# A graph layer and a routed feed-forward layer on one core: rows in a ring of 12 groups, scatters and stores placed tile by tile, and one power of 12 columns a group

### What does this kernel compute?

```python
def _layernorm(x, axis=-1, eps=1e-05):
    m = jnp.mean(x, axis=axis, keepdims=True)
    v = jnp.var(x, axis=axis, keepdims=True)
    return (x - m) / jnp.sqrt(v + eps)

# first layer
degree = jnp.sum(adj_matrix, axis=-1)
d_inv_sqrt = jnp.power(degree, -0.5)
d_inv_sqrt = jnp.where(jnp.isinf(d_inv_sqrt), 0.0, d_inv_sqrt)
norm_adj = adj_matrix * d_inv_sqrt[:, :, None] * d_inv_sqrt[:, None, :]
transformed = jnp.einsum('bnf,of->bno', node_features, W) + b
x = x + relu(jnp.einsum('bnm,bmo->bno', norm_adj, transformed))    # node_features = layernorm(x)

# second layer, on xf = layernorm(x)
H = jax.nn.gelu(xf @ W1 + b1, approximate=False)                   # 128 -> 512
probs = jax.nn.softmax(H @ Wg + bg, axis=-1)                       # 8 experts
assign = jnp.argmax(probs, axis=-1)
for e in range(8):
    y = H @ Wd[e] + bd[e]                                          # 512 -> 128
    out = out + jnp.where((assign == e)[:, None], probs[:, e:e + 1] * y, 0.0)
x = x + out
```

### What does the change do?

- GpSimd raises all 12 columns in one instruction a pass, into `pow_out`. ScalarE copies four of them into `rows` (`rstd_copy`); VectorE normalizes from `pow_out`.
- `rows` and `index` are rings of 12 groups instead of 6. GpSimd scatters 10 tiles in three passes instead of 12; the 32 tiles left over are scattered during the join and the first quads of phase B, and the stores trail by some quads until they catch up (`scattered_by`, `stored_by`).
- VectorE takes `x`'s statistics for the next group between its degree sums and the use of the power, instead of ahead of the moments; the first layer's separate mean is gone.
- VectorE normalizes two of the four tiles of the first layer, and ScalarE two (`DVE_TILES`, 3 before).
- The first list covers 22 groups (20 quads) instead of 24 (22 quads); its steps are spread over the passes of VectorE, and those of the second list over four quads.
- The interleaved passes between the phases are replaced by one written-out `join` for TensorE, ScalarE and VectorE; the loops of phase A on GpSimd, ScalarE and VectorE, and of phase B on GpSimd and SyncE, are unrolled fully. The paced add ahead of each store quad is gone.

The diff, cut to its core:

```diff
-DVE_TILES = 3
+DVE_TILES = 2
 UA, UB = 6, 6
-EARLY_GROUPS = 24
+UR = 12
+EARLY_GROUPS = 22
 EARLY_QUADS = (EARLY_GROUPS * GT - E * (P - 1)) // GT
 LATE_QUADS = QUADS - EARLY_QUADS
 LIST_QUADS = max(EARLY_QUADS, LATE_QUADS)
+JOIN = GROUPS + 1
+STORE_LAG = 4
 
 
 class Step:
@@ -60,6 +64,19 @@
         self.fixed = isinstance(k, int)
 
 
+def scattered_by(c):
+
+    even = 10 * (min(c, JOIN - 1) - 3) // 3
+    joined = 5 * max(0, min(c - JOIN + 1, STORE_LAG))
+    return max(0, min(TILES - E, even + joined + max(0, c - JOIN + 1 - STORE_LAG)))
+
+
+def stored_by(q):
+
+    done = next(n for n in itertools.count() if scattered_by(JOIN + n) == TILES - E)
+    return max(0, min(TILES, T * q, T * (min(q, done) - STORE_LAG + 1) + (T + 1) * max(0, q - done)))
+
...
@@ -320,8 +328,8 @@
                 eng.dma_start(table[bass.ds(r, P)], filler[:]).then_inc(fill_in, 16)
 
         def table_written(eng, groups):
-            for s in range(UA):
-                eng.wait_ge(scattered[s], 16 * T * len(range(s, groups, UA)))
+            for s in range(UR):
+                eng.wait_ge(scattered[s], 16 * T * len(range(s, groups, UR)))
 
...
                     table_written(sp, EARLY_GROUPS)
                     for n in range(UB):
                         load_tiles(sp, Step(UB, 0, n), range(T))
 
-            def body_b(k, c):
-                if isinstance(k, int) and c == UB - 1:
+            phase_a(sp, body)
+            for n in range(UB, QUADS):
+                q = Step(UB, 0, n)
+                if n == EARLY_QUADS - 4:
                     fill(sp, range(E))
+                if n == EARLY_QUADS:
                     sp.wait_ge(listed, 2)
-                if isinstance(k, int) and c == B_LOOP - 1:
                     sp.wait_ge(fill_in, 16 * (1 + E))
                     table_written(sp, GROUPS)
-                q = quad(k, c + UB - 1)
-                if q and not (q.fixed and q.n < UB):
-
-                    sp.wait_ge(res_ok, T * (q.n - UB + 1))
-                    load_tiles(sp, q, range(T))
-
-            phase_a(sp, body)
-            both(body, body_b)
-            phase_b(sp, body_b)
+                sp.wait_ge(res_ok, T * (n - UB + 1))
+                load_tiles(sp, q, range(T))
 
...
@@ -414,67 +417,59 @@
                                pattern=[[1, P]], channel_multiplier=-1)
             pool.affine_select(out=upto[:], in_=upto[:], compare_op=ALU.is_ge, fill=0.0, base=0,
                                pattern=[[1, E], [-1, E]], channel_multiplier=0).then_inc(const_pool, 1)
-            def powers1(g):
-
-                pool.wait_ge(stat, g.n + 1)
-                after(pool, xhat_act, g.n)
-                after(pool, xhat_ok, g.n)
-                pool.tensor_tensor(pow_out[:], pow_in[:, T:3 * T], minus_half[:], ALU.pow).then_inc(pow1, 1)
-
-            def powers2(g):
-
-                pool.wait_ge(stat, g.n + 3)
-                pool.tensor_tensor(rows[:, g.slot, :, C_RSTD], pow_in[:, 0:T], minus_half[:, 0:T], ALU.pow
-                                   ).then_inc(pow2, 1)
-
-            def scatter(g):
-
-
-                pool.wait_ge(row_ok, g.n + 1)
-                after(pool, numbered, g.n)
-                if not (g.fixed and g.n == GROUPS - 1):
-                    pool.tensor_tensor(rows[:, (g.slot + 1) % UA, :, C_TOK], rows[:, g.slot, :, C_TOK],
-                                       group_tokens[:], ALU.add).then_inc(numbered, 1)
-                for t in range(T):
-                    pool.indirect_dma_start(table, bass.IndirectOffsetOnAxis(ap=index[:, g.slot, t:t + 1], axis=0),
-                                            rows[:, g.slot, t], None).then_inc(scattered[g.slot], 16)
-
-            def body(k, c):
-                if g := group(k, c + 1):
-                    powers1(g)
-                if g := group(k, c - 1):
-                    powers2(g)
-                if g := group(k, c - 4):
-                    scatter(g)
-                if isinstance(k, int) and c == 0:
+            def powers(c):
+
+                pool.wait_ge(stat, c + 2)
+                after(pool, xhat_act, min(c + 1, GROUPS))
+                after(pool, xhat_ok, min(c + 1, GROUPS))
+                after(pool, x2hat_ok, c - 1)
+                after(pool, rstd_in, c - 1)
+                pool.tensor_tensor(pow_out[:], pow_in[:], minus_half[:], ALU.pow).then_inc(power, 1)
+
+            def number(g):
+
+                s = g.n % UR
+                pool.wait_ge(scattered[s], 16 * T * (g.n // UR))
+                pool.tensor_tensor(rows[:, s, :, C_TOK], rows[:, s, :, C_TOK], ring_tokens[:], ALU.add
+                                   ).then_inc(numbered, 1)
+
+            def scatter(tile):
+
+                n, t = divmod(tile, T)
+                if t == 0:
+                    pool.wait_ge(row_ok, n + 1)
+                    after(pool, numbered, n - UR + 1)
+                    pool.wait_ge(rstd_in, n + 1)
+                pool.indirect_dma_start(table, bass.IndirectOffsetOnAxis(ap=index[:, n % UR, t:t + 1], axis=0),
+                                        rows[:, n % UR, t], None).then_inc(scattered[n % UR], 16)
+
+            for c in range(A_FIRST, JOIN):
+                powers(c)
+                for tile in range(scattered_by(c - 1), scattered_by(c)):
+                    scatter(tile)
+                if UR <= c + 1 < GROUPS:
+                    number(Step(UA, 0, c + 1))
+                if c == 0:
                     pool.wait_ge(ffn_in, 16 * 4)
                     pool.tensor_copy(wg_sb[:, :, 0:E], wg_in[:]).then_inc(const_pool, 1)
 
             last_token = pool.to_reg(TOKENS - 1)
 
-            def store(q):
-                if not q.fixed:
-                    pool.wait_ge(res_ok, T * (q.n + 1))
-
-                after(pool, paced, q.n)
-                pool.tensor_tensor(pace_out[:, q.slot:q.slot + 1], pace[:], pace[:], ALU.add).then_inc(paced, 1)
-                for t in range(T):
-                    if q.fixed:
-                        pool.wait_ge(res_ok, T * q.n + t + 1)
-
-                    pool.indirect_dma_start(
-                        out_rows, bass.IndirectOffsetOnAxis(
-                            ap=token[:, q.slot, t:t + 1], axis=0),
-                        result[:, q.slot, t], None, bounds_check=last_token, oob_is_err=False,
-                    ).then_inc(stored[q.slot], 16)
-
-            def body_b(k, c):
-                if q := quad(k, c - 1):
-                    store(q)
-
-            phase_a(pool, body)
-            both(body, body_b)
-            phase_b(pool, body_b)
+            def store(tile):
+                slot, t = tile // T % UB, tile % T
+                pool.wait_ge(res_ok, tile + 1)
+
+                pool.indirect_dma_start(
+                    out_rows, bass.IndirectOffsetOnAxis(ap=token[:, slot, t:t + 1], axis=0),
+                    result[:, slot, t], None, bounds_check=last_token, oob_is_err=False,
+                ).then_inc(stored[slot], 16)
+
+            for q in range(QUADS + 1):
+                for tile in range(scattered_by(JOIN + q - 1), scattered_by(JOIN + q)):
+                    scatter(tile)
+                for tile in range(stored_by(q - 1), stored_by(q)):
+                    store(tile)
+
             for s in range(UB):
                 pool.wait_ge(stored[s], 16 * T * len(range(s, QUADS, UB)))
...
                     linear(cur)
-                if isinstance(k, int) and c == JOIN:
-                    yhat_transposes(Step(UB, 0, 0))
                 if two:
                     hidden_chunk(two, 2)
                     hidden_chunk(two, 3)
-                if three and not (isinstance(k, int) and c >= JOIN):
+                if three:
                     ranks(three)
 
...
                 prev, cur, nxt = quad(k, c - 1), quad(k, c), quad(k, c + 1)
-                if isinstance(k, int) and c == 0:
-                    pe.wait_ge(listed, 1)
                 if isinstance(k, int) and c == B_LOOP - 1:
                     pe.wait_ge(listed, 2)
 
...
                     hidden_b(cur, 1)
-                three = group(k, c + JOIN - 3)
-                if isinstance(k, int) and three:
-                    ranks(three)
...
@@ -654,8 +642,29 @@
                 if prev:
                     expert(prev, 3, expert_column(pe, prev, 3))
 
+            def join(g30, g31, q0, q1):
+
+                x2_transposes(g31)
+                gate(g30)
+                logits(g30)
+                hidden_chunk(g31, 0)
+                hidden_chunk(g31, 1)
+                yhat_transposes(q0)
+                ranks(g30)
+                hidden_chunk(g31, 2)
+                hidden_chunk(g31, 3)
+                hidden_b(q0, 0)
+                yhat_transposes(q1)
+                gate(g31)
+                hidden_b(q0, 1)
+                logits(g31)
+                hidden_b(q0, 2)
+                hidden_b(q0, 3)
+                ranks(g31)
+
             phase_a(pe, body)
-            both(body, body_b)
```

(216 more changed lines are left out.)

96 lines of the change are left out of this document (52 added, 44 removed).

### What does the profiler show before the change?

The page is one execution under the profiler, slowest core; times in us unless marked ns, Lnnn a source line. Parts: engine busy times, 40 slices in busy tenths (PEclk is TensorE's granted clock), DMA queues, the critical chain, the costliest instruction groups (busy, mean ns, idle before and its releaser), DMA issues.

```text
span 534.0 us, 14762 instructions
## 1 busy us (share of the span) xinstructions
PE 485.8 (91%) x3329; PEld 395.7 (74%) x3330; DVE 434.7 (81%) x2015; ACT 329.9 (62%) x692; POOL 365.2 (68%) x419
## 2 busy tenths in 40 slices
PE   2599999999999999999787998999999999999992
PEld 2477676676776766766554897999999999999992
DVE  5889999999999999999865678777777777777762
ACT  1467877877877778778565555555555555555550
POOL 3236888888888888888844676466566566665664
PEclk9989999999999999999989999999999999999997
DMA  9923243233333233311134232333222232332110
GB/s 227 277 80 100 75 113 110 85 111 104 89 111 100 87 116 97 93 39 38 43 87 94 69 91 82 91 97 87 77 80 80 82 82 82 83 88 71 36 40 15
DMA packets 68978, 48.17 MB, mean 90 GB/s; under 512 B 9011, under 2 KB 64567, under 8 KB 68928
## 3 DMA queue, kind: packets, MB, share of 16 engines
q1 hardware_dynamic: 58976, 29.73, 22.5%
q0 software_dynamic: 8448, 17.52, 9.5%
q10 hardware_dynamic: 1504, 0.35, 0.3%
HBM read 29.42 MB, written 18.66 MB: 90 GB/s over the span
## 4 chain that ended last, share of the span: by engine, by line
PE 46%; POOL 28%; issue 15%; DVE 6%; ACT 2%; DMA 1%; DVEq 0%; POOLq 0%; SPq 0%; ACTq 0%
POOL table L439 15%; POOL pow_out L422 9%; PE ps_h L608 6%; PE ps_h L610 6%; PE ps_h L609 6%; PE ps_a L622 5%; PE ps_f L622 5%; PE ps_g L622 5%; PE ps_u L622 5%; PE ps_x L597 3%; POOL rows L427 2%; POOL rows L436 1%; ACT hidden L718 1%; PE ps_g L543 1%; PE ps_f L503 1%
## 5 line engine op out<-in xcount | busy, mean ns | idle before, releaser
L465 POOL DMA_INDIRECT out_dram<-result,token x136 | 135.1, 993 | 52.9 <-issue 28.2
L439 POOL DMA_INDIRECT table<-rows,index x128 | 130.5, 1020 | 37.7 <-issue 35.1
L759 ACT ACTIVATE hidden_q<-ps_h,b_col 128x512 f32<-128x512 f32 x136 | 93.4, 687 | 94.2 <-PE ps_h L610 94.2
L718 ACT ACTIVATE hidden<-ps_h,b_col 128x512 f32<-128x512 f32 x128 | 85.1, 696 | 37.9 <-PE ps_h L533 37.6
L422 POOL TENSOR_TENSOR pow_out<-pow_in,minus_half 128x8 f32<-128x8 f32 x32 | 53.4, 1670 | 30.4 <-DVE pow_in L899 29.8
L531 PE MATMUL ps_h<-x2hat_hi,w_hi 128*128 128x512 f32 x128 | 57.2, 447 | 10.6 <-issue 5.4
L608 PE MATMUL ps_h<-yhat_hi,w_hi 128*128 128x512 f32 x136 | 65.0, 478 | 1.5 <-issue 0.9
L503 PEld LDWEIGHTS ps_f<-adj_t,xhat 128*128 128x128 f32 x256 | 32.6, 199 | 33.0 <-issue 30.7
L610 PE MATMUL ps_h<-yhat_hi,w_lo 128*128 128x512 f32 x136 | 53.9, 396 | 0.0
L609 PE MATMUL ps_h<-yhat_lo,w_hi 128*128 128x512 f32 x136 | 53.5, 393 | 0.0
L532 PE MATMUL ps_h<-x2hat_lo,w_hi 128*128 128x512 f32 x128 | 51.5, 403 | 0.0
(11 more groups left out here) (140 smaller groups left out, 1170.9 us busy)
## 6 DMA issues: line engine op xcount, KB each, us to landing
rows_b<-table SPq DMA_DIRECT2D x136, 69.5 KB, 1.9
x_in<-in_x_dram SPq DMA_DIRECT2D x32, 256.0 KB, 3.2
adj_in<-in_adj_dram SPq DMA_DIRECT2D x32, 256.0 KB, 3.7
out_dram<-result,token POOLq DMA_INDIRECT x136, 2.3
wd_sb<-in_L_ffn_Wd_dram SPq DMA_DIRECT2D x4, 512.0 KB, 8.0
table<-rows,index POOLq DMA_INDIRECT x128, 2.6
table<-filler SPq DMA_DIRECT2D x9, 69.5 KB
bd_all<-in_L_ffn_bd_dram SPq DMA_DIRECT2D x1, 512.0 KB, 6.2
```

The lines of the kernel that those rows point to most:

```text
L439: pool.indirect_dma_start(table, bass.IndirectOffsetOnAxis(ap=index[:, g.slot, t:t + 1], axis=0), rows[:, g.slot, t], None).then_inc(scatt ...
L465: pool.indirect_dma_start(out_rows, bass.IndirectOffsetOnAxis(ap=token[:, q.slot, t:t + 1], axis=0), result[:, q.slot, t], None, bounds_ch ...
L718: act.activation(hidden[:, c], ps_h[c % 2][:], ACT.Gelu, bias=b1_col[:, c:c + 1]).then_inc(h_sb, 1)
L759: act.activation(hidden_q[:, q.slot2, c], ps_h[c % 2][:], ACT.Gelu, bias=b1_col[:, c:c + 1]).then_inc(bh_sb, 1)
```

### What were the times without the change?

| | before |
|---|---|
| time, median of 3 runs | 537.0 us (535.34 to 537.55) |
| time of the profiled execution | 535.9 us |
| its span | 534.0 us |
| PE (TensorE) busy | 485.8 us, 91% |
| DVE (VectorE) busy | 434.7 us, 81% |
| ACT (ScalarE) busy | 329.9 us, 62% |
| POOL (GpSimd) busy | 365.2 us, 68% |
| mean granted clock of TensorE | 0.983 |

### Did it help?

Slower: a run takes 2.6% more time than it did.

| | before | after |
|---|---|---|
| time, median | 537.23 us (4 runs) | 550.59 us (549.79 to 552.94, 4 runs) |
| ratio to before, 95% interval | | 1.0263 (1.0224 to 1.0303) |
| span of the profiled execution | 534.0 us | 548.1 us |
| PE busy | 485.8 us | 486.0 us |
| DVE busy | 434.7 us | 432.2 us |

The change made the kernel 2.6% slower. GpSimd has 18 us less to do, and TensorE as much as before; it waits more.

What follows compares the result with a forecast made beforehand. The prediction took GpSimd's late power to bound phase A before the change and TensorE after it, with TensorE holding phase B. Phase A, join and phase B summed as 537 - 12 - 4 + 0 = 521 us, range 512 to 531 us.

Steps and rivals of the forecast that it cites:

- The late power sets the pass, and GpSimd has no slack: Phase A before the change: GpSimd's work of about 8.1 us fills the 8.06 us pass; VectorE waits 0.43 us for the power.
- TensorE becomes the next limit, at 7.65 us a pass: Phase A after the change: TensorE bounds a pass at 7.65 to 7.7 us, 0.4 us less; minus 12 us over some 30 passes.
- The strongest way to the other side: Phase A: later power and ScalarE's extra work lengthen a pass by 0.25 us, join wins nothing; about 545 us, slower chance 0.06.
- Two thirds of a scatter less in a pass: Phase A, GpSimd: fewer scatters in each pass save 0.87 us of its work, leaving it about 6.9 us with the single power.
- The join takes back 4 us: Join between the phases: a written-out order and lists in small pieces may take back about 4 us.
- Phase B adds 0: Phase B: TensorE holds it at 60.00 of 60 us, and late scatters fit GpSimd's idle time, so 0 change.

### Why was the prediction wrong: three losses that its sum did not have?

The forecast was 521 us, 3% faster: 12 us less in phase A, 4 us less in the join, nothing in phase B. The kernel takes 550.6 us, 2.6% slower than before (ratio 1.0263, 1.0224 to 1.0303). Three separate parts of the change made it slower, against 7.0 us that its join won, and each was undone by itself in the changed kernel. The largest is the second tile of the first normalization that ScalarE took over: giving it back to VectorE took 10.9 us off (539.7 us). Ending the second list one quad earlier took 7.0 us off (543.6 us), and placing scatters and stores as before 6.0 us (544.6 us). The first two together gave 533.1 us, faster than before (0.9932, 0.9913 to 0.9951), so their gains add up. All three together were not run; if the third adds up too, they come to 526.7 us, an estimate from 550.6 - 10.9 - 7.0 - 6.0.

**"The late power sets the pass, and GpSimd has no slack": borne out.** Before the change GpSimd waited for another engine for only 0.3 us in twelve passes of 8.06 us, and VectorE waited 0.43 us a pass for the power. After it, VectorE's wait is 0.3 us in eleven passes, GpSimd idles 1.5 us a pass, and its power of 12 columns takes 2.30 us (estimated 2.35). These terms were sized well. VectorE's was not: of its 7.6 us of work a pass 7.1 us were to be left, and the trace has 54.43 / 60 x 8.29 = 7.5 us.

**"TensorE becomes the next limit, at 7.65 us a pass": wrong.** This is the step that failed first. A pass takes 8.29 us, and TensorE is busy in only 55.15 of 60 us. The prediction summed each engine's work and took the largest. What limits is a loop over three engines, each piece of which waits for the one before: VectorE's `rows` and statistics (2.5 us), GpSimd's power, with VectorE's `x` statistics beside it in nearly the same time (2.6 us), VectorE's shift (0.6 us), and then on ScalarE two `xhat` tiles, a copy, a hidden activation and `agg` (2.6 us), which VectorE's next `rows` needs: 8.3 us. ScalarE's total, 47.66 of 60 us, looks harmless; but its second tile lies inside this loop, while the tile taken off VectorE lay beside it, where VectorE now waits 0.66 us a pass. With that one tile back on VectorE the pass fell to 7.92 us, still not 7.65, with VectorE busy in 58.11 of 60 us; phase A then ended 0.8 us earlier than in the kernel before, where the forecast had 12 us. The power's length counts for little: with its first result 0.63 us earlier the pass fell by 0.13 us only, and the time by 4.6 us. ScalarE's copy (0.18 us) lies in the loop too and was not taken out by itself. The strongest way to the other side that the prediction named was a pass longer by 0.25 us, from the power's later result and from ScalarE's extra tile and copy, which delay the hand-offs to TensorE. The pass did grow by 0.23 us, mainly for the tile, though by the hand-off to VectorE; the chance of 0.06 for a slower kernel was far too small. That way's 545 us did not hold either: it had nothing won in the join and nothing lost behind it.

**"Two thirds of a scatter less in a pass": true of GpSimd, worth nothing for the pass.** With all four scatters back in each pass it took 8.31 instead of 8.29 us.

**"The join takes back 4 us": right in kind, too small.** From the end of phase A to the first expert 34.86 us remain of 41.82 us, so it took back 7.0 us. It hid most of the loss of phase A, which was 9.7 us at its end. Not all of these 7.0 us need be won: the list of the early groups was made in the join before, and is now spread over three passes of phase A, which are 0.3 to 0.6 us longer than the others.

**"Phase B adds 0": wrong.** The prediction looked at GpSimd's room for the late scatters, which was there, and not at the second list of table tiles, whose steps the change spreads over four quads behind other work of VectorE. TensorE waits for the list at a fixed place of its program, ahead of quad 6, though the list's entries are first needed at quad 20. It was complete some 8 us before TensorE came to that place, and is now 4 us late: TensorE stood for 4.1 us, and then ran at a mean granted clock of 0.53, so mostly at the lower of its two levels, for 5 us. With the list ended one quad earlier, the gap and the low clock are both gone, and the kernel 7.0 us faster; GpSimd's load in these quads, which stayed the same, is ruled out. That the clock of the array depends on how busy it has just been is what the Trainium skill states in "TensorE: Matmul & The Clock Gate", part 1 (What's actually happening); the trace agrees, with a granted clock of 1.00 while TensorE was full ahead of the gap and 0.53 behind it.

**The end: not in the sum at all.** GpSimd's last DRAIN, the instruction behind its last wait, takes 9.2 us instead of 3.0 us, with every store landed and no engine at work. It was 9216 ns in each of seven kernels with the new placement of scatters and stores, and 3.0 us with the old placement in the otherwise changed kernel, which was 6.0 us faster for it. Not the cause: the small add ahead of the stores (put back: 9.2 us), the written-out loops (alone in the kernel before: 3.0 us), the number of semaphores (18 instead of 12 in the kernel before: 3.3 us; 22 in the changed kernel: 9.2 us; 18 in the changed kernel with the old placement: 3.0 us). Nor is it a load of instructions: a read of 8 KB falls into this DRAIN in the changed kernel, but it falls into the one of 3.0 us with the old placement too, and into none with the small adds put back. Which part of the placement does it, the ten scatters in three passes, scatters mixed among the stores or stores that trail, stays open, and so does what the DRAIN does in that time.

### What carries over to other kernels?

When an engine stops being the limit, don't take the next-busiest engine for the new one: follow one item through the timeline around the loop, add what lies between two passes of the same instruction, and ask of each piece of moved work whether it lands inside that loop or beside it. Work spread thinly over later steps needs its deadline checked in every engine's program: here the wait stopped TensorE for 4.1 us and then cost some 2.4 us by the lower clock as well. And compare the two ends of the traces, behind the last computing instruction, before explaining anything else: here the sequencers' lines showed 6.2 us that the busy times didn't.

### What did the runs show of the hardware?

GpSimd's DRAIN at the end of a kernel is neither short nor fixed: 3.0 to 3.3 us (3009 ns twice, 3017 and 3344 ns) in four kernels, and exactly 9216 ns in seven others, all with the same 264 indirect DMA instructions. The Trainium skill, in "VectorE: DVE Perf Modes" (The DRAIN you can't avoid), sets VectorE's own flushes apart from the DRAINs of a kernel's preamble and postamble, which it gives as about 12 ns on all five engines. In the trace of the changed kernel those at the start are of that size on four engines (7 to 10 ns), but 177 ns on GpSimd; those at the end took 0.12 us on SyncE, 0.7 to 0.8 us on ScalarE and TensorE, 0.6 us on VectorE and 9.2 us on GpSimd. Where the two differ, the measurement decides.

A power on GpSimd took 1.00, 1.67 and 2.30 us for 4, 8 and 12 columns of 128 partitions. By the line through these three I estimate 0.35 us for its start and 0.16 us for each column.
